# Gate columns folded into the first and last product of a two-layer graph network

## The diff under test

The gate weights, less the mean of each of their columns over the 512 rows, become 8 more columns of the first stage's product (the part of the gates that comes from the input) and of the product with fcW (the part that comes from the layers). The latter are made in the first stage: the rows of fcW are transposed in 8 steps and multiplied with the centred gate weights, and so is the bias fcb. The gates of a tile are the sum of both parts, multiplied once at the end by the reciprocal deviation of the second layer norm. The per-tile transposes, ScalarE's copy, the gate products and VectorE's copy of them are gone. The product with fcW is made in two groups of 256 and 264 columns, each over all 8 blocks of rows, which go round three banks; the input is added to each group by itself. The sums of the nodes' own shares are issued and read an iteration part earlier. W2 is loaded before fcW.

```diff
+PARTS1 = [(0, THIRD), (THIRD, 2 * THIRD), (2 * THIRD, WIDE + EXPERTS)]
+PARTS2 = [(n * THIRD, (n + 1) * THIRD) for n in range(3)]
+PARTS3 = [(0, D // 2), (D // 2, D + EXPERTS)]
+LATE_STEP = COUNT_STEPS + 6
+FOLD_STEP = LATE_STEP + 3 * KH
+FOLDED = 360
...
-            return 3 * min(g, NT) + max(g - NT, 0)
+            return 3 * min(g, NT) + 2 * max(g - NT, 0)
+
+        def by_node(n, t):
+
+            return bank((1, (2 * t + 1) % 3)[n])[:, 512 - 2 * HEADS:512]
+
+        def folded(c):
+
+            return bank(3 * (c % 2))[:, FOLDED + c // 2 * EXPERTS:FOLDED + (c // 2 + 1) * EXPERTS]
...
-            pieces = [(fcW, fc_hi, fc_lo, k) for k in range(KH // 2)] + [(W2, w2_hi, w2_lo, k) for k in range(KH)]
+            pieces = [(W2, w2_hi, w2_lo, k) for k in range(KH)] + [(fcW, fc_hi, fc_lo, k) for k in range(KH // 2)]
             for n, (w, hi, lo, k) in enumerate(pieces):
-                to_hi, to_lo = (a[:, k, 0:H] if w is W2 else a[:, k * H:(k + 1) * H] for a in (hi, lo))
-                if w is W2 and k >= 2:
-                    pool.wait_ge(wa_part, k - 1)
+                to_hi, to_lo = (a[:, k:k + 1, 0:H] if w is W2 else a[:, 2 * k:2 * k + 2, 0:D] for a in (hi, lo))
+                if 2 <= n < KH + 2:
+                    pool.wait_ge(wa_part, n - 1)
+                if n >= KH + 2:
+                    pool.wait_ge(fc_turned, 2 * (n - KH - 1))
                 pool.dma_start(staged(n, w), piece_of(w, k)).then_inc(late_in[n % 2], 16)
                 pool.wait_ge(late_in[n % 2], 16 * (n // 2 + 1))
-                pool.tensor_copy(to_hi, stage[:, n % 2, :])
+                pool.tensor_copy(to_hi, staged(n, w))
                 pool.drain()
-                pool.tensor_tensor(to_lo, stage[:, n % 2, :], to_hi.bitcast(F32), ALU.subtract)
+                pool.tensor_tensor(to_lo, staged(n, w), to_hi.bitcast(F32), ALU.subtract)
...
+            def fold_turn(c):
+
+                if not 0 <= c < KH:
+                    return
+                n = KH + c // 2
+                pe.wait_ge(late_in[n % 2], 16 * (n // 2 + 1))
+                if c >= 1:
+                    pe.wait_ge(fc_copied, c)
+                for j in range(KD):
+                    mm = pe.transpose(bank(7)[:, j * P:(j + 1) * P], stage[:, n % 2, c % 2 * D + j * P:c % 2 * D + (j + 1) * P], ident[:])
+                mm.then_inc(fc_turned, 1)
+
+            def fold(c):
+
+                if not 0 <= c <= KH:
+                    return
+                if c < KH:
+                    pe.wait_ge(fc_copied, c + 1)
+                else:
+                    pe.wait_ge(fcb_spread, 1)
+                turned = prod[:, c % 2 * D:(c % 2 + 1) * D] if c < KH else fcb_wide
+                for j in range(KD):
+                    pe.matmul(folded(c), turned[:, j * P:(j + 1) * P], gate_c[:, j, :], start=(j == 0), stop=(j == KD - 1))
+
...
+                fold(t.n - FOLD_STEP)
                 if t.early(1):
                     pe.wait_ge(w_lo_done, KD)
                     pe.wait_ge(w_hi_done, KD)
                     pe.wait_ge(wa_ready, 1)
-                for part in range(3):
-                    cols, w = bank(3 * t.s + part)[:, 0:THIRD], slice(part * THIRD, (part + 1) * THIRD)
+                for part, (first, end) in enumerate(PARTS1):
+                    cols, w = bank(3 * t.s + part)[:, 0:end - first], slice(first, end)
                     for k in range(KD):
                         a = slice(k * P, (k + 1) * P)
...
+                    q, w = 2 * t + part, slice(*PARTS3[part])
+                    if q >= 3:
+                        pe.wait_ge(copied, 3 * NT + q - 2)
                     if part == 0:
-                        if t >= 1:
-                            pe.wait_ge(copied, 3 * NT + t)
-                        pe.matmul(bank(0), one_rows[:], fcb_rows[:], start=True, stop=False)
-                    for k in range(part * KH // 2, (part + 1) * KH // 2):
-                        a, w = slice(k * P, (k + 1) * P), slice(k * D, (k + 1) * D)
-                        pe.matmul(bank(0), act_hi[:, g % 2, a], fc_hi[:, w], start=False, stop=False)
-                        pe.matmul(bank(0), act_hi[:, g % 2, a], fc_lo[:, w], start=False, stop=False)
-                        mm = pe.matmul(bank(0), act_lo[:, g % 2, a], fc_hi[:, w], start=False, stop=(k == KH - 1))
-                    if part == 1:
-                        mm.then_inc(product_done, 1)
+                        pe.wait_ge(own_read, NT + min(t + 2, NT))
+                    cols = bank(q % 3)[:, 0:w.stop - w.start]
+                    pe.matmul(cols, one_rows[:], fcb_rows[:, w], start=True, stop=False)
+                    for k in range(KH):
+                        a = slice(k * P, (k + 1) * P)
+                        pe.matmul(cols, act_hi[:, g % 2, a], fc_hi[:, k, w], start=False, stop=False)
+                        pe.matmul(cols, act_hi[:, g % 2, a], fc_lo[:, k, w], start=False, stop=False)
+                        mm = pe.matmul(cols, act_lo[:, g % 2, a], fc_hi[:, k, w], start=False, stop=(k == KH - 1))
+                    mm.then_inc(product_done, 1)
 
...
-                def gate_turn(t):
-                    if not 0 <= t < NT or n == 0:
-                        return
-                    pe.wait_ge(xn2_ready, t + 1)
-                    if t >= 1:
-                        pe.wait_ge(xT_ready, t)
-                    for k in range(KD):
-                        mm = pe.transpose(bank(1)[:, k * P:(k + 1) * P], result[:, t % 2, D + k * P:D + (k + 1) * P], ident[:])
-                    mm.then_inc(xn2_turned, 1)
-
-                def gate_product(t):
-                    if not 0 <= t < NT or n == 0:
-                        return
-                    pe.wait_ge(xT_ready, t + 1)
-                    pe.wait_ge(own_read, NT + min(t + 5, NT))
-                    if t >= 1:
-                        pe.wait_ge(terms_read, t)
-                    for k in range(KD):
-                        mm = pe.matmul(bank(2)[:, 16:16 + EXPERTS], xT[:, k * P:(k + 1) * P], gate_cols[:, k, :], start=(k == 0), stop=(k == KD - 1))
-                    mm.then_inc(terms_done, 1)
 
...
-                        pe.matmul(sums_of(half), hot_q[:, g % 2, half, :], msgq[:], start=False, stop=True)
-                    if g >= 1:
-                        pe.wait_ge(own_read, g)
-                    if n == 0 and t >= 2:
-                        pe.wait_ge(copied, 3 * (t - 2) + 2)
-                    pe.matmul(by_node, hot[:, g % 2, :], beta_t[:, s, 0, j, :, :].rearrange("p v h -> p (v h)"), start=True, stop=False)
-                    pe.matmul(by_node, hot_q[0:C1, g % 2, 0, :], beta_t[0:C1, s, 1, j, :, :].rearrange("p v h -> p (v h)"), start=False, stop=False)
-                    pe.matmul(by_node, one_rows[0:1, :], one_zero[:].rearrange("p v h -> p (v h)"), start=False, stop=True).then_inc(sums_done, 1)
+                        mm = pe.matmul(sums_of(half), hot_q[:, g % 2, half, :], msgq[:], start=False, stop=True)
+                    mm.then_inc(sums_done, 1)
+
+                def own_sums(t):
+
+                    if not 0 <= t < NT:
+                        return
+                    g, b = nth_tile(n, t), batch_of(t)
+                    s, j = nth_batch(n, b) % 2, t - BATCHES[b][0]
+                    pe.wait_ge(alpha_ready, nth_batch(n, b) + 1)
+                    if n == 0:
+                        if g >= 1:
+                            pe.wait_ge(own_read, g)
+                        if t >= 2:
+                            pe.wait_ge(copied, 3 * (t - 2) + 2)
+                    elif t >= 3:
+                        pe.wait_ge(copied, 3 * NT + 2 * (t - 2))
+                    shares = by_node(n, t)
+                    pe.matmul(shares, hot[:, g % 2, :], beta_t[:, s, 0, j, :, :].rearrange("p v h -> p (v h)"), start=True, stop=False)
+                    pe.matmul(shares, hot_q[0:C1, g % 2, 0, :], beta_t[0:C1, s, 1, j, :, :].rearrange("p v h -> p (v h)"), start=False, stop=False)
+                    pe.matmul(shares, one_rows[0:1, :], one_zero[:].rearrange("p v h -> p (v h)"), start=False, stop=True).then_inc(own_summed, 1)
 
...
                 for i in range(-6, NT + 3):
                     product(i, 0)
                     if n == 0:
                         product(i, 1)
                     turn(i + 1)
+                    if n == 1:
+                        own_sums(i + 2)
                     for b, stage in batches_at(i):
...
                     product(i, 2 - n)
-                    gate_turn(i - 2)
-                    gate_product(i - 3)
                     sums(i + 2)
+                    if n == 0:
+                        own_sums(i + 2)
                 overfull(pe, n, overfull_tile)
...
-                late_columns(i - COUNT_STEPS - 6)
+                if LATE_STEP <= i < FOLD_STEP:
+                    for k in range((i - LATE_STEP) * 4 // 3, (i - LATE_STEP + 1) * 4 // 3):
+                        late_columns(k)
...
```

(136 more changed lines are left out.)

69 lines of the change are left out of this document (33 added, 36 removed).

## What the kernel has to compute

```python
def gat_conv(x, src, dst, W, att_src, att_dst, bias):
    h = (x @ W).reshape(N, HEADS, HID)
    a_src = jnp.sum(h * att_src, axis=-1)
    a_dst = jnp.sum(h * att_dst, axis=-1)
    e = jax.nn.leaky_relu(a_src[src] + a_dst[dst], NEG_SLOPE)
    m = jax.ops.segment_max(e, dst, num_segments=N)
    e = jnp.exp(e - m[dst])
    s = jax.ops.segment_sum(e, dst, num_segments=N)
    alpha = e / (s[dst] + 1e-16)
    msg = alpha[:, :, None] * h[src]
    return jax.ops.segment_sum(msg, dst, num_segments=N).reshape(N, HEADS * HID) + bias

h = relu(gat_conv(layernorm(x), src, dst, W1, att_src1, att_dst1, b1))
h = relu(gat_conv(h, src, dst, W2, att_src2, att_dst2, b2))
x = x + h @ fcW + fcb
xn = layernorm(x)
gates = xn @ gate_w                      # 10000 x 8
cg = sinkhorn(gates)                     # 8 iterations over rows and columns
vals, idx = top_k(cg.T, 1250)            # the tokens of each expert
# each expert's 512 x 512 product on its tokens, averaged over a token's experts
x = x + combine(idx, (xn[idx] @ experts) * (vals > 0.5))
```

## The kernel as it stood

| | |
|---|---|
| time, median of three | 3240.26 us |
| the profiled execution | 3243.26 us, span 3241.5 us |
| busy share of the span | TensorE 88%, VectorE 72%, GpSimd 45%, ScalarE 29% |
| granted TensorE clock, mean | 0.933 |
| first stage | to about 545 us |
| first layer's pass | about 575 to 1744 us |
| second layer's pass | about 1865 to 2722 us |
| choice of tokens and experts | about 2760 us to the end |
| second layer, 2200 to 2600 us | 288 of the gates' product instructions, 8 a tile: 36 tiles, 11.1 us each |
| first stage, 330 to 485 us | TensorE busy 155.00 of 155 us, VectorE 122.40 |

### One profiled run, no edit

The page is one execution under the profiler, slowest core; times in us unless marked ns, Lnnn a source line. Parts: engine busy times, 40 slices in busy tenths (PEclk is TensorE's granted clock), DMA queues, the critical chain, the costliest instruction groups (busy, mean ns, idle before and its releaser), DMA issues.

```text
span 3241.5 us, 50400 instructions
## 1 busy us (share of the span) xinstructions
PE 2863.4 (88%) x17059; PEld 2579.5 (80%) x17060; DVE 2322.5 (72%) x6243; ACT 925.9 (29%) x1799; POOL 1453.1 (45%) x1473
## 2 busy tenths in 40 slices
PE   8999996699999999999995598999999997117998
PEld 8999996599999999999995477777777776116776
DVE  6787785777776677667663688888888885787662
ACT  2222221222222222222220234444444443202332
POOL 6762012753443443443113755566555521006776
PEclk9999998799999999999997699999999998558999
DMA  3344553244344343443431244555555553105787
GB/s 119 121 134 138 150 157 108 77 113 117 103 123 113 110 118 101 118 118 101 122 106 57 86 147 152 166 170 166 161 165 168 164 165 137 44 0 109 139 143 131
DMA packets 219746, 400.05 MB, mean 123 GB/s; under 512 B 95778, under 2 KB 96046, under 8 KB 219480
## 3 DMA queue, kind: packets, MB, share of 16 engines
q1 hardware_dynamic: 139080, 261.43, 25.7%
q0 software_dynamic: 80400, 135.28, 18.4%
HBM read 290.20 MB, written 145.82 MB: 135 GB/s over the span
## 4 chain that ended last, share of the span: by engine, by line
PE 67%; DVE 14%; issue 7%; POOL 6%; DVEq 4%; DMA 1%; ACT 1%; POOLq 0%; SPq 0%; ACTq 0%
PE ps L1219 10%; PE ps L1221 9%; PE ps L1220 9%; PE ps L1181 4%; PE ps L1183 4%; PE ps L1182 4%; PE ps L1244 3%; PE ps L1230 3%; PE ps L1231 3%; PE ps L1232 3%; PE ps L1278 2%; PE ps L1280 2%; PE ps L1279 2%; POOL src_att L815 2%; POOL dst_att L815 2%
## 5 line engine op out<-in xcount | busy, mean ns | idle before, releaser
L1219 PE MATMUL ps<-w_hi,act_hi 128*128 128x344 f32 x1896 | 623.7, 329 | 0.0
L1221 PE MATMUL ps<-w_hi,act_lo 128*128 128x344 f32 x1896 | 606.6, 320 | 0.0
L1220 PE MATMUL ps<-w_lo,act_hi 128*128 128x344 f32 x1896 | 606.0, 320 | 0.0
L815 POOL DMA_INDIRECT near_h<-h_rows,src_ok x158 | 161.9, 1024 | 581.7 <-DVEq L1803 542.8
L1003 ACT ACTIVATE msg_hi<-near_h,alpha_t 128x256 fp32r<-128x256 f32 x632 | 269.9, 497 | 419.8 <-PE ps L1287 398.1
L815 POOL DMA_INDIRECT src_att<-att_rows,src_ok x316 | 306.7, 971 | 169.1 <-issue 95.7
L1219 PEld LDWEIGHTS ps<-w_hi,act_hi 128*128 128x128 f32 x1896 | 357.3, 188 | 2.8
L815 POOL DMA_INDIRECT dst_att<-att_rows,dst_ok x316 | 317.9, 1006 | 88.7 <-issue 88.7
L1221 PEld LDWEIGHTS ps<-w_hi,act_lo 128*128 128x128 f32 x1896 | 357.1, 188 | 0.0
L1220 PEld LDWEIGHTS ps<-w_lo,act_hi 128*128 128x128 f32 x1896 | 357.0, 188 | 0.0
L1017 ACT ACTIVATE act_hi<-ps 128x1024 fp32r<-128x1024 f32 x158 | 162.0, 1025 | 673.6 <-PE ps L1244 669.8
(11 more groups left out here) (367 smaller groups left out, 6159.2 us busy)
## 6 DMA issues: line engine op xcount, KB each, us to landing
own<-h_rows SPq DMA_DIRECT2D x158, 512.0 KB
h_rows<-h_out SPq DMA_DIRECT2D x79, 512.0 KB, 2.9
h_rows<-result SPq DMA_DIRECT2D x79, 512.0 KB
x_in<-in_x_dram SPq DMA_DIRECT2D x78, 256.0 KB
x_plus<-in_x_dram SPq DMA_DIRECT2D x78, 256.0 KB, 3.4
out_dram<-result SPq DMA_DIRECT2D x78, 256.0 KB
xn_rows<-result SPq DMA_DIRECT2D x78, 256.0 KB
ew_raw<-in_L_ffn_experts_dram SPq DMA_DIRECT2D x8, 1024.0 KB, 13.1
```

The costliest lines, as they stand in the source:

```text
L815: pool.indirect_dma_start(out=to, out_offset=None, in_=rows_of, in_offset=bass.IndirectOffsetOnAxis(ap=index, axis=0), bounds_check=end, o ...
L1219: pe.matmul(cols, act_hi[:, g % 2, a], w2_hi[:, k, w], start=(k == 0), stop=False)
L1220: pe.matmul(cols, act_hi[:, g % 2, a], w2_lo[:, k, w], start=False, stop=False)
L1221: mm = pe.matmul(cols, act_lo[:, g % 2, a], w2_hi[:, k, w], start=False, stop=(k == KH - 1))
```

## Timing with the edit

The edit cost 1.4% of the run time.

The changed kernel took 3290.45 us (median of four, 3282.95 to 3291.01) against 3241.08 us for the kernel before in the same rounds. The ratio is 1.0145, 95% interval 1.0132 to 1.0159: slower by 49 us, where 3207 us had been forecast, and outside the range of 3178 to 3240.

The account below looks back on a forecast made before the run. The second layer, with TensorE and VectorE nearly tied, sets about 857 us of the end; after the change VectorE was to bound it. 3240 - 49 (second layer and tail) + 16 (mainly first stage) gave about 3207 us, range 3178 to 3240.

Parts of the forecast that it names:

- folding the gate weights into fcW: First stage, bound by TensorE: 32 transposes and nine small products were to cost about 12 us.
- The second layer's removed work: Second layer: TensorE loses 1.25 us a tile of gate work, falling to about 9.2; VectorE becomes the bound at about 10.25.
- The 10.1 us of own work: Second layer: VectorE's 11.1 us a tile, less waits of 0.45 and 0.59 us, leave about 10.1 us of own work.
- The second layer's tile time: Second layer: three banks and earlier shares take away waits; tile at 10.5 us, 0.55 to 0.6 less.
- The forecast of 49 us: Second layer and tail: 79 tiles give 45 us, the tail without gate turn and gate product about 4 more.
- Wider first-stage products and crowded late columns: First stage: 12 products per tile grow by 8 columns, about 3 us in all; squeezed late columns may add a little.
- The strongest way to the other side: Second layer bound by VectorE and its chain with TensorE: none of 1.25 us returns, about 3258 us; slower given 0.12.

## Afterwards

### Why the prediction was wrong

The change made the kernel 49 us slower, 3290 us against 3241, by two waits that it brought in, each worth about 50 us: TensorE's wait for a copy by ScalarE in the first stage, and VectorE's wait for a store in the second layer; without both the same change takes 3191.9 us, 1.6% less than the kernel before.

**The first stage, where the main cause of the loss lies.** The prediction said that folding the gate weights into fcW costs 32 transposes and nine small products, about 12 us. The term cost 61.6 us: with the fold left out the kernel took 3228.9 us. The price of the work was about right: a step of this stage takes 7.49 us with the fold's transposes and products and no wait, and 6.16 us without the fold, so the work is 1.33 us a step, 10.6 us in eight steps. What failed was to price the work alone on an engine that runs in order. The fold's products stand in the same step as the transposes, with ScalarE's copy between, and ScalarE makes that copy only after its deviation, which waits for VectorE's statistics. TensorE had no idle time in this stage to take a wait from (155 of 155 us busy between 330 and 485 us before the change). It stood still 28.3 us in eight of the nine steps. Moving the fold one step later, with the same instructions, gave 51 us: 3290.5 to 3239.3 us.

The wait is only part of the 61.6 us that this stage lost. A step with the wait takes 13.58 us, one without it 7.49. Of the 6.09 us between them 2.99 are the wait itself; 0.88 are the fold's eight small products (1.69 for 0.81 us) and 2.05 the 36 large products (7.86 for 5.81), which run slower after the pause. An estimate from these numbers, with the step shown taken for all eight: 28.3 us of waits, 8 x (0.88 + 2.05) = 23.4 us of slower products and 10.6 us of work make 62 us. The granted clock shows why the products are slower, by these stretches of the nine steps of the kernel after and of the one with the fold a step later (stretch: length, busy time and count of TensorE, weight loads, VectorE, ScalarE and GpSimd, then granted clock, DMA share and GB/s):

```profile
484.00:604.00 120.00, 91.10 (x474) 88.98 (x473) 35.54 (x116) 17.67 (x43) 12.33 (x9) 0.77 0.22 70
```

```profile
484.00:557.00 73.00, 70.26 (x463) 69.59 (x461) 34.91 (x113) 17.60 (x43) 12.43 (x9) 0.95 0.34 111
```

Before the change the last nine steps (484 to 541 us) ran at a granted clock of 1.00. In the slow part of a step the products start 0.287 us apart (13 of them from 514.21 to 517.94), in the fast part 0.16: the lower and the upper level, 1.2 and 2.4 GHz. The Trainium skill, in "TensorE: Matmul & The Clock Gate", section "Wait — 56ns, not 53.3ns?", gives the distance of two products on a cold array as their columns over 1.2 GHz; for 344 columns that is an estimate of 287 ns, and the trace agrees. On a warm array it gives columns over 2.4 GHz plus 2.5 ns, by estimate 146 ns; here 158 to 160 ns were measured, and the measurement decides.

**The second layer's removed work.** The prediction took 1.25 us a tile from TensorE, at 0.12 us for each of the 48 narrower products, which left TensorE about 9.2 us a tile, and said that VectorE would then be the bound at about 10.25. The first half was borne out: the products of 256 and 264 columns start 0.12 us apart, VectorE's idle time before the low parts and before the shares' sums fell from 76.9 us to 17.8 (the latter wait now stands before the gather), and with the sum put back a tile without a batch takes 9.34 us where it took 10.16. The second half was not: over five such tiles TensorE is busy without a break (46.70 of 46.70 us) and VectorE is not (40.39), so VectorE is no bound there. The 10.1 us of own work that the prediction gave VectorE are a mean over tiles with and without batches, and more than its busy time: before the change it was busy 328.92 of the 400 us from 2200 to 2600, 9.1 us for each of 36 tiles.

**The second layer's tile time.** The step that failed here is "three banks and the earlier shares take away waits. I put the tile at 10.5". It looked at the waits that the change removes and not at what the earlier sum comes up against. The first half of a tile's sum with the input now stands half an iteration earlier and writes a buffer that the stores of the tile two before still read: the stores are issued at 2458.76 and 2459.14 us, the later one takes 4.47 us, and the sum starts only at 2463.74 us, after 1.82 us of waiting. Over the pass VectorE waits 41.1 us for stores, the chain that ended last runs through them for 20.5% of the stretch from 2200 to 2600 us, and the pass with its tail gains 13.4 us where 49 were forecast. With the sum in its old place the kernel took 3239.8 us; with the sum in its new place and a third buffer it took 3238.9 us. The forecast of 49 us was too low for a pass without that wait: with the sum put back and the fold a step later the pass with its tail is 969.1 - 906.5 = 62.6 us shorter than before the change.

**The rest.** Wider first-stage products and crowded late columns were put at 3 us and a little more; without the fold the stage is as long as before the change, to 0.3 us. The strongest way to the other side, 3258 us, named the second layer as the place where nothing would come back. The second layer did give little back, 36 us less than forecast; but the larger part of the distance from the forecast, 47 of 83 us, came from the first stage, and neither the forecast nor its way to the other side had any wait there.

### What to carry to other kernels

Work added to an engine that is never idle is priced by its chain, not by its instructions: if its input passes through another in-order engine within the same step, put the consumer one step after the producer. When an instruction is moved earlier, list what its output buffer is still being read by, stores included; here one more buffer of 512 columns was worth about 50 us. When two parts of a change each bring a wait, undo them one at a time and then together: the total hid a gain of 49 us.

### What had not been expected of the hardware

Short pauses came at nearly twice their own length, by the clock. In the step shown TensorE stood still for 2.99 us, and the small products and the first 15 large products behind the pause ran at the lower level; the nine steps were granted 0.77 on average. The lower clock cost 2.05 us on the large products, two thirds of the pause itself, and 0.88 us on the small ones. With the fold a step later, one pause of 2.01 us was left in the first step, which was granted 0.74; the eight steps behind it, with the same small products and no pause, were granted 1.00.

In the first of the nine steps, TensorE's wait was 11.1 us and not 3. VectorE was late there with the end of the late columns, an index list and an operation on one element per partition that took 2.26 us at 492.20 us, beside a GpSimd operation of 2.33 us begun at 492.11; in the step shown that operation takes 0.16 us. With the fold a step later the two met again, and took 2.31 us and 2.38 us. That the one holds up the other was not tried.
